# Reordering the engines' programs and PSUM banks of a Macaron block, and taking the first norm's inverse root on GpSimd

**Trace summary.** The page is one execution under the profiler, slowest core; times in us unless marked ns, Lnnn a source line. Parts: engine busy times, 40 slices in busy tenths (PEclk is TensorE's granted clock), DMA queues, the critical chain, the costliest instruction groups (busy, mean ns, idle before and its releaser), DMA issues.

```text
span 139.0 us, 3376 instructions; the slowest of 8 cores (136.5 to 139.0 us)
## 1 busy us (share of the span) xinstructions
PE 126.8 (91%) x1299; PEld 79.3 (57%) x1299; DVE 110.5 (79%) x244; ACT 70.8 (51%) x127; POOL 73.3 (53%) x88
## 2 busy tenths in 40 slices
PE   6999969989997999899999999979899999999940
PEld 2345346645565656545677867757554575556720
DVE  6985399699996797984969998779746889989840
ACT  4185615477549469768796204440444374344300
POOL 2000737924794579669669848862194632363000
PEclk9999989999999999999999999999999999999995
DMA  4799870000000000000000000000000000003031
GB/s 132 152 294 275 245 246 21 0 0 0 0 0 2 5 2 0 0 5 0 5 0 5 2 5 5 0 5 0 5 0 0 0 0 5 0 19 132 0 117 55
DMA packets 4837, 6.04 MB, mean 43 GB/s; under 512 B 464, under 2 KB 3792, under 8 KB 4816
## 3 DMA queue, kind: packets, MB, share of 16 engines
q1 hardware_dynamic: 4816, 5.77, 14.5%
HBM read 4.72 MB, written 1.05 MB: 42 GB/s over the span
## 4 chain that ended last, share of the span: by engine, by line
PE 67%; DMA 9%; DVE 7%; ACT 6%; SPq 3%; issue 3%; POOL 1%; DVEq 0%; ACTq 0%; POOLq 0%
PE ps L1242 22%; PE ps L1311 11%; PE ps L1332 11%; DMA wd<-w_down 9%; PE ps L1439 6%; PE ps L1466 6%; PE ps L1460 3%; DVE xT L858 2%; PE ps L1260 2%; PE ps L1392 2%; PE ps L1346 1%; ACT elu_e L545 1%; ACT elu_e L550 1%; SPq L304 1%; DVE wd L724 1%
## 5 line engine op out<-in xcount | busy, mean ns | idle before, releaser
L401 POOL TENSOR_TENSOR hT<-h,hT 128x512 f16<-128x512 f32 x19 | 23.6, 1245 | 34.1 <-ACT hT L527 33.7
L520 ACT ACTIVATE silu<-ps 128x512 f32<-128x512 f32 x24 | 14.3, 594 | 18.8 <-PE ps L1311 17.5
L1311 PE MATMUL ps<-xT,wg 128*128 128x512 f16 x92 | 23.8, 382 | 0.0
L1242 PE MATMUL ps<-xT,wu 128*128 128x512 f16 x92 | 23.8, 381 | 0.0
L1332 PE MATMUL ps<-wd,hT 128*128 128x256 f16 x168 | 21.6, 274 | 1.9 <-DVE wd L724 1.4
L1332 PEld LDWEIGHTS ps<-wd,hT 128*128 128x128 f16 x168 | 16.4, 98 | 8.2 <-issue 2.0
L869 DVE SCALAR_TENSOR_TENSOR h<-ps,silu 128x512 f32<-128x512 f32 x23 | 15.6, 686 | 5.2 <-PE ps L1242 3.4
L527 ACT ACTIVATE hT<-h 128x512 f16<-128x512 f32 x23 | 14.3, 626 | 8.0 <-DVE h L869 8.0
L1242 PEld LDWEIGHTS ps<-xT,wu 128*128 128x128 f16 x92 | 9.1, 98 | 9.5 <-issue 0.6
L1311 PEld LDWEIGHTS ps<-xT,wg 128*128 128x128 f16 x92 | 9.0, 98 | 8.3 <-issue 0.5
L1242 PE MATMUL ps<-xT,wqkv 128*128 128x512 f16 x48 | 11.5, 379 | 0.7 <-DVE xT L858 0.7
(11 more groups left out here) (124 smaller groups left out, 227.2 us busy)
## 6 DMA issues: line engine op xcount, KB each, us to landing
xr<-x SPq DMA_DIRECT2D x4, 256.0 KB, 7.2
wg<-w_gate SPq DMA_DIRECT2D x3, 256.0 KB, 7.1
wu<-w_up SPq DMA_DIRECT2D x3, 256.0 KB, 8.1
wd<-w_down SPq DMA_DIRECT2D x1, 768.0 KB, 12.0
wqkv<-w_qkv SPq DMA_DIRECT2D x1, 768.0 KB, 10.3
out<-xr SPq DMA_DIRECT2D x3, 256.0 KB, 2.3
wo<-w_out SPq DMA_DIRECT2D x1, 256.0 KB, 10.3
out<-xr SPq DMA_DIRECT2D x2, 128.0 KB, 3.9
```

Of the source, the lines that this page charges most:

```text
L401: nc.gpsimd.tensor_tensor(hT16[:, s // KF, s % KF, 1, :], h32[:, n % 2, :], hT16[:, s // KF, s % KF, 0, :], ALU.subtract).then_inc(h_lo_do ...
L520: nc.scalar.activation(silu[:, n % 2, :], ps[:, GATE_BANK[n], :], ACT.Silu, scale=W_SCALE / XN_UP).then_inc(silu_done, 1)
L1242: last = nc.tensor.matmul(dst, stationary, moving, start=(i == 0), stop=(i == len(terms) - 1))
L1311: last = nc.tensor.matmul(ps[:, GATE_BANK[n], :], stationary, moving, start=(i == 0), stop=(i == len(terms) - 1))
```

**Timings so far.**

- time, median of 3 runs: 140.59 us (140.26 to 140.82)
- the profiled execution's own time: 140.82 us
- its span: 139.0 us (cores 136.5 to 139.0 us)
- TensorE matmul busy: 126.8 us (91%)
- VectorE busy: 110.5 us (79%)
- GpSimd busy: 73.3 us (53%)
- ScalarE busy: 70.8 us (51%)
- DMA, mean: 43 GB/s

**Reference program.**

```python
# x: (8, 1024, 256) float32; hidden width 768; 16 heads of 16
def ffn(x):
    gate = x @ wg.T; up = x @ wu.T            # int32 weights times 1/127
    return (silu(gate) * up) @ wd.T

def attention(x):
    q, k, v = split(x @ qkv_w + qkv_b)        # heads of 16
    q = elu(q) + 1; k = elu(k) + 1
    context = q . cumsum(outer(k, v))         # causal, along the 1024 rows
    norm = q . cumsum(k)
    return (context / (norm + 1e-6)) @ out_w + out_b

x = x + 0.5 * ffn(layernorm(x))
x = x + attention(layernorm(x))
x = x + 0.5 * ffn(layernorm(x))
```

**Modification.** The layer norms' later helpers, all products and all masks stay as they are. The change reorders the calls of all four engines, moves the semaphore waits of TensorE with them, gives out the PSUM banks anew, and takes 17 warm-up products instead of 21 ahead of the first ones. The first norm's 1/sqrt was a ScalarE Sqrt, a VectorE reciprocal and one Newton step; it is now GpSimd's `pow` with exponent -0.5, one for each pair of tiles. `apply_tile`, which normalises, still uses a scalar_tensor_tensor for norms 1 and 2 and a tensor_scalar for norms 3 to 6. `decide` moves behind the last residuals. The diff, cut to its core:

```diff
-XT_BANK = ((0, 1), (0, 7), (1, 5), (3, 0), (2, 3), (4, 5))
-GATE_BANK = (2, 4, 6, 0, 4, 6, 1, 0, 7, 1, 3, 7, 5, 7, 1, 5, 6, 1, 7, 2, 5, 7, 2, 7)
-UP_BANK = (3, 5, 7, 1, 5, 4, 5, 6, 4, 5, 6, 4, 6, 2, 4, 7, 2, 6, 1, 4, 6, 1, 4, 0)
-DOWN_BANK = ((2, 3), (0, 2), (0, 3), (5, 6))
-QK_BANK = ((3, 6, 7, 1), (4, 7, 6, 4))
-RT_BANK = ((0, 1, 2, 3), (0, 1, 2, 3))
-V_BANK = ((4, 5), (6, 5))
-KT_BANK = ((2, 6), (4, 7))
-OUT_BANK = ((7, 6), (0, 3))
-ST_BANK = (5, 5)
-DEN_BANK = (5, 5)
-SC_BANK = ((0, 1, 2, 3), (0, 1, 2, 3), (0, 1, 2, 3), (0, 1, 2, 3), (0, 1, 2, 3), (0, 1, 2, 3), (0, 1, 2, 3), (4,
-    5, 6, 7))
-NUM_BANK = (7, 6, 4, 6, 4, 5, 1, 4)
-CHECK_BANK = 3
+XT_BANK = ((5, 0), (6, 3), (6, 7), (0, 5), (3, 6), (1, 0))
+GATE_BANK = (3, 7, 3, 4, 6, 2, 0, 7, 2, 6, 1, 5, 4, 1, 6, 2, 0, 3, 1, 3, 4, 7, 3, 6)
+UP_BANK = (6, 4, 6, 0, 0, 1, 6, 1, 0, 3, 0, 0, 7, 2, 5, 1, 6, 4, 6, 0, 3, 1, 0, 2)
+DOWN_BANK = ((5, 4), (3, 1), (2, 5), (1, 3))
+QK_BANK = ((5, 5, 7, 0), (4, 0, 7, 5))
+RT_BANK = ((3, 5, 7, 2), (2, 5, 4, 3))
+V_BANK = ((5, 3), (4, 6))
+KT_BANK = ((2, 3), (0, 0))
+OUT_BANK = ((2, 0), (5, 1))
+ST_BANK = (4, 0)
+DEN_BANK = (6, 0)
+SC_BANK = ((5, 6, 1, 2), (1, 2, 3, 4), (2, 3, 6, 7), (1, 2, 6, 7), (1, 2, 4, 5), (4, 5, 6, 7), (6, 7, 2, 3), (4,
+    5, 1, 2))
+NUM_BANK = (1, 5, 3, 0, 1, 6, 7, 2)
+CHECK_BANK = 5
...
-WARM = (19, 2)
+WARM = (14, 3)
...
+            nc.gpsimd.memset(minus_half[:, :], -0.5).then_inc(pool_consts_ready, 1)
...
+            def first_pow(b, i):
+                pair = slice(2 * i, 2 * i + 2)
+                pool.wait_ge(pool_consts_ready, 1)
+                pool.wait_ge(first_var, 2 * b + i + 1)
+                nc.gpsimd.tensor_tensor(rstd[:, pair], var_eps[:, pair], minus_half[:, pair],
+                                        ALU.pow).then_inc(first_rstd, 1)
...
             def program(split, b):
+                first_pow(b, 0)
+                first_pow(b, 1)
                 lo_of_h(split, b, 0)
-                if split:
-                    rest_of_constants()
                 lo_of_h(split, b, 1)
                 lo_of_h(split, b, 2)
                 pow_rstd(b, 2)
                     clear_v(0)
                 lo_of_h(split, b, 3)
...
                 lo_of_h(split, b, 8)
                 lo_of_h(split, b, 9)
+                add_b_out(b, 0)
                 lo_of_h(split, b, 10)
-                add_b_out(b, 0)
+                if split:
+                    rest_of_constants()
                 q_or_k(b, 0, 0)
-                odd_q(b, 0, 0)
+                pow_rstd(b, 4)
                 q_or_k(b, 0, 1)
-                pow_rstd(b, 4)
                 q_or_k(b, 0, 2)
                 q_or_k(b, 0, 3)
+                odd_q(b, 0, 0)
                 odd_q(b, 0, 1)
+                if split:
+                    clear_v(1)
                 q_times_kcum(b, 0, 0)
...
-            def root_of(b, i):
-
-                pair = slice(2 * i, 2 * i + 2)
-                act.wait_ge(first_var, 2 * b + i + 1)
-                nc.scalar.activation(root[:, pair], var_eps[:, pair], ACT.Sqrt).then_inc(first_root, 1)
-
...
 
-
-            def squares(own_t):
-                return nc.vector.scalar_tensor_tensor(out=square[:, own_t], in0=guess[:, own_t], scalar=-0.5,
-                                                      in1=guess[:, own_t], op0=ALU.mult, op1=ALU.mult)
-
-            def products(own_t):
-                return nc.vector.tensor_tensor(product_v[:, own_t], square[:, own_t], var_eps[:, own_t], ALU.mult)
-
-            def rstds(own_t):
-                return nc.vector.scalar_tensor_tensor(out=rstd[:, own_t], in0=product_v[:, own_t], scalar=1.5,
-                                                      in1=guess[:, own_t], op0=ALU.add, op1=ALU.mult)
...
-            def first_ln_stats(b):
-
-                a, c = slice(0, 2), slice(2, 4)
-                at = b * N_FIRST
-                dve.wait_ge(x_loaded[0][0], 16 * (b + 1))
-                nc.vector.bn_stats(stats[:, 0, :], xr[:, 0, 0, :])
-                nc.vector.bn_stats(stats[:, 1, :], xr[:, 0, 1, :]).then_inc(first_steps, 1)
+            def first_ln_stats(b, i):
+
+                pair = slice(2 * i, 2 * i + 2)
+                at = b * N_FIRST + 3 * i
+                dve.wait_ge(x_loaded[0][i], 16 * (b + 1))
+                nc.vector.bn_stats(stats[:, 2 * i, :], xr[:, 0, 2 * i, :])
+                nc.vector.bn_stats(stats[:, 2 * i + 1, :], xr[:, 0, 2 * i + 1, :]).then_inc(first_steps, 1)
                 own(first_steps, at + 1)
-                sums_of_stats(a).then_inc(first_steps, 1)
-                dve.wait_ge(x_loaded[0][1], 16 * (b + 1))
-                nc.vector.bn_stats(stats[:, 2, :], xr[:, 0, 2, :])
+                sums_of_stats(pair).then_inc(first_steps, 1)
                 own(first_steps, at + 2)
-                means(a).then_inc(first_steps, 1)
+                means(pair).then_inc(first_steps, 1)
                 own(first_steps, at + 3)
-                variances(a).then_inc(first_var, 1)
-                nc.vector.bn_stats(stats[:, 3, :], xr[:, 0, 3, :]).then_inc(first_steps, 1)
-                own(first_steps, at + 4)
-                sums_of_stats(c).then_inc(first_steps, 1)
-                dve.wait_ge(first_root, 2 * b + 1)
-                nc.vector.reciprocal(guess[:, a], root[:, a]).then_inc(first_steps, 1)
-                own(first_steps, at + 5)
-                means(c).then_inc(first_steps, 1)
-                own(first_steps, at + 6)
-                squares(a).then_inc(first_steps, 1)
-                own(first_steps, at + 7)
-                variances(c).then_inc(first_var, 1)
-                own(first_steps, at + 8)
-                products(a).then_inc(first_steps, 1)
-                own(first_steps, at + 9)
-                rstds(a).then_inc(first_rstd, 1)
-
-            def first_ln_apply(b):
-
-                c = slice(2, 4)
-                at = b * N_FIRST
-                dve.wait_ge(first_root, 2 * b + 2)
-                nc.vector.reciprocal(guess[:, c], root[:, c]).then_inc(first_steps, 1)
-                own(first_rstd, 2 * b + 1)
-                apply_tile(0, 0)
-                own(first_steps, at + 10)
-                squares(c).then_inc(first_steps, 1)
-                apply_tile(0, 1).then_inc(xn_ready, 1)
-
-            def second_ln_apply(b):
-                c = slice(2, 4)
-                own(first_steps, b * N_FIRST + N_FIRST)
-                products(c).then_inc(second_product, 1)
-                own(second_product, b + 1)
-                rstds(c).then_inc(first_rstd, 1)
-                own(first_rstd, 2 * b + 2)
-                for t in (2, 3):
+                variances(pair).then_inc(first_var, 1)
+
+            def first_ln_apply(b, i):
+
+                dve.wait_ge(first_rstd, 2 * b + i + 1)
+                for t in (2 * i, 2 * i + 1):
                     last = apply_tile(0, t)
                 last.then_inc(xn_ready, 1)
...
-                first_ln_stats(b)
-                first_ln_apply(b)
-                second_ln_apply(b)
+                first_ln_stats(b, 0)
+                first_ln_stats(b, 1)
+                first_ln_apply(b, 0)
+                first_ln_apply(b, 1)
                 if split:
                     up16(0)
                 lo_of_xt(split, b, 1, 0)
                 lo_of_xt(split, b, 1, 1)
+                if split:
+                    up16(1)
                 gate_times_up(split, b, 0)
                 if split:
-                    up16(1)
                     up16(2)
                 gate_times_up(split, b, 1)
+                gate_times_up(split, b, 2)
                 if split:
                     down16()
-                gate_times_up(split, b, 2)
                 ln_stats(b, 2)
                 gate_times_up(split, b, 3)
-                gate_times_up(split, b, 4)
                 ln_apply(b, 2, 0)
                 ln_apply(b, 2, 1)
+                gate_times_up(split, b, 4)
                 lo_of_xt(split, b, 2, 0)
                 lo_of_xt(split, b, 2, 1)
                 gate_times_up(split, b, 5)
                 if split:
                     masks()
+                gate_times_up(split, b, 6)
                 lo_of_h(split, b, 5)
-                gate_times_up(split, b, 6)
-                if split:
-                    biases()
+                if split:
+                    lo_of_w(0, wqkv, wqkv16)
+                gate_times_up(split, b, 7)
                 residual(split, b, 0, 0)
                 residual(split, b, 0, 1)
-                gate_times_up(split, b, 7)
                 ln_stats(b, 3)
...
                 lo_of_xt(split, b, 3, 1)
+                gate_times_up(split, b, 11)
                 lo_of_h(split, b, 11)
                 residual(split, b, 1, 0)
                 residual(split, b, 1, 1)
                 ln_stats(b, 4)
+                ln_apply(b, 4, 0)
                 v_bank(split, b, 0, 0)
-                if split:
-                    lo_of_w(1, wo, wo16)
```

(242 more changed lines are left out.)

192 lines of the change are left out of this document (74 added, 118 removed).

**After the run.** The kernel now needs 1.0% less time.

| | before | changed |
|---|---|---|
| median of 4 runs | 140.65 us | 139.59 us |
| ratio, 95% interval | | 0.9895 (0.987 to 0.9919) |
| the profiled execution, its span | | 139.2 us, 137.1 us |
| cores' spans in it | 136.5 to 139.0 us | 135.3 to 137.1 us |

A forecast was written before the change was run, and what follows sets the result against it. TensorE was taken to bound the kernel. Gains of 0.8 + 0.7 + 0.4 + 0.3 + 0.3 = 2.5 us, less the tail and 0.5 us of bank waits, left about 1.5 us: 139.1 us, range 137.3 to 141.1 us.

The forecast's parts named there:

- TensorE bounds the kernel: Whole kernel: TensorE multiplies for 126.8 of 139.0 us, so gain can only come out of its waits and the tail.
- 0.8 us by a gate product in the 1.4 us wait for w_down: Ahead of the first down product: one more gate product (0.86 us) fills about 0.8 us of the longest wait, 1.4 us.
- 0.7 us by the up product ahead of the projection: Ahead of the projection: an up product between transpose and projection should make the 0.7 us wait for xT vanish.
- 0.4 us from an earlier kT: TensorE's 0.6 us wait for GpSimd's kT: one ScalarE copy and one GpSimd product fewer ahead of it gain 0.4 us.
- 0.3 us net at score 7: Attention: score 7 waits 0.6 us less for normalising; second half's output 0 waits perhaps 0.3 us for a mask.
- 0.3 us from missing GpSimd: Normalising tensor_scalar, 399 to 1360 ns: an excess of 0.95 us counts only where a projection waits; 0.3 us allowed.
- Nothing from the first norm: First norm: no gain, as VectorE takes the second pair's statistics before normalising and a four-column pow took 1.02 us.
- The tail, priced by a flag 0.5 us behind the last residual: Kernel's end: the flag comes about 0.5 us behind the last residual, counted as a loss; the chain ended in VectorE's flag load.
- 0.5 us for new waits of tighter banks: TensorE's products: the new, tighter PSUM banks were expected to bring new waits costing 0.5 us.

**Why the prediction was right in direction and size, and where its steps missed.**

The main cause of the measured outcome is the reordering: the new orders of the engines' programs and the new PSUM banks let TensorE go on where it had waited. Two stretches show it, by medians over the cores at full clock, which two other chips granted. The first feed-forward layers, from the second hidden block's gate product to the first projection, fell from 31.54 to 29.70 us, and attention from its first score to the second feed-forward layer from 39.36 to 37.72 us, together 3.5 us. TensorE's idle time in them fell from 1.5 us to none and from 1.44 to 0.72 us. With the first norm's pow alone put into the kernel before, neither stretch moved by more than 0.05 us. TensorE's own order, the other engines' orders and the banks were never changed apart, so their shares are not shown.

Against it stand 0.35 us from the projection to the first score and 1.4 us in the tail. Of the tail's loss 1.0 us is the flag's: with the flag written ahead of the last two residuals the kernel took 136.04 us instead of 137.01 us, and the time from the last product to the end fell from 6.39 to 5.35 us. The other 0.35 us (5.00 us before the change) that run does not give back; it wrote the flag one residual later than the kernel before.

- **TensorE bounds the kernel.** Right. A forced idle time of 2.6 us ahead of the first down product cost 3.9 us of time: the stage grew by 2.55 us on every core, and on three by another 1.7 us at a lower clock.
- **0.8 us by a gate product in the 1.4 us wait for w_down.** Missed. The page shows the slowest core, and only that core of the eight had the wait, as its w_down landed late. The others had none, and four of them reached the projection at about the same time (45.4 to 45.7 us, it 45.5 us), since a granted clock of 0.81 cost them 2.8 us there. A second trace of the kernel before has no such wait on any core.
- **0.7 us by the up product ahead of the projection.** Right: the wait is gone. With it went 0.3 us for xn and, where a core had it, 0.5 us for a low part of h, which were not counted.
- **0.4 us from an earlier kT.** Missed. That wait fell by 0.1 us only, and a new one of 0.7 us came, for odd q. Both odd-q operations of the first half now stand behind those of k on GpSimd, where one of them had been ahead; the second of them overlaps VectorE's scans and takes 1957 ns instead of 1040. The stage from the projection to score 0 grew by 0.35 us.
- **0.3 us net at score 7.** Right in kind, mis-sized on both sides. The 0.6 us wait for the normalised chunk is gone, and so are waits of 0.2 and 0.6 us that were not counted; the new wait for the mask is 0.7 us, not 0.3. Idle time fell by 0.7 us in all. Another 0.9 us are fewer busy microseconds for the same products, which no term held. Counted from the start of one group of products to the start of the next, the projections into q, k and v and the one out of attention took 0.4 us less, the score-times-v groups 0.2 us, the transposes of xn 0.16 us: the same product takes less where another neighbour follows, as in score-times-v with 0.87 to 0.90 us ahead of denominators or key-value products and 1.01 us elsewhere. No run tried the neighbours one by one.
- **0.3 us from missing GpSimd.** Missed. The sixteen tensor_scalar of norms 3 to 6 took 7.6 us before and 7.8 us after, the longest 1358 ns, and three of them are long in both kernels. The reordering did not take them out of GpSimd's way, so no gain is to be put down to them.
- **Nothing from the first norm.** Nearly right. The stages up to the second hidden block's gate product are shorter by 0.48 us in sum, and with the first norm alone changed the ratio was 0.999 (0.995 to 1.003). A pow for two columns took 0.71 to 0.81 us.
- **The tail, priced by a flag 0.5 us behind the last residual.** Missed in size and in path. The flag does come 0.42 us behind the residual, but it costs 1.0 us. The prediction took the chain to end in VectorE's load of the flag. What follows is TensorE's branch, 3.4 to 4.5 us on every core; it began 0.4 us ahead of the last product's end before the change and 2.2 us behind it after. Before the change it hid behind the last store, which landed last on all eight cores (4.1 to 5.1 us behind the last product); now it ends about 3 us after that store.
- **0.5 us for new waits of tighter banks.** One such wait appeared, and it is the mask's 0.7 us told above: the output product got a bank that the last chunk's mask still had to read. No other new wait of TensorE is for a bank.

Terms missed on both sides came near to cancelling: 2.5 us of gain against 1.0 us of cost were forecast, 4.0 us against 1.75 us are what the stages show at full clock. There the kernel gains 2.3 us (ratio 0.9833). On the chip of the result it gains 1.1 us by the medians, and that this comes within 0.5 us of the forecast 1.5 us is in part luck. What differs in the traces is mainly the clock of the stage ahead of the first projection: 0.81 for part of it, which cost cores 4 to 7 2.8 us in the changed kernel and 0.8 to 1.6 us before, while on cores 0 to 3 the cost fell from 2.8 to 1.2 to 1.7 us. In all four executions of the changed kernel there cores 4 to 7 were the longer ones (136.8 to 138.0 us against 135.2 to 137.1 us). Of the kernel before only one execution's cores are on record, so it is not shown that the difference follows from the change.

**What to carry to other kernels.**

Read waits on all cores before you price one: the page is that of the slowest core, and a wait for a DMA may be its alone. Where every engine jumps on a flag at the end, the jump can be what ends last; write the flag early, then look at what each engine waits for at the common end, since once the jump runs beside the last stores they can be what bounds it, as here. An operation moved out of one engine's critical order can land beside an operation of another that slows it: look for the tile that is waited for next, and compare the longest duration with the median.

**What the runs showed of the hardware.**

TensorE's branch on the flag, over a float32 copy of the whole program, took 3.4 to 4.5 us on every core; the branches of the other engines took under 0.1 us. The last store landed 2.7 to 3.2 us behind the last product when the jump came after it, and 4.0 to 5.1 us behind it when the jump ran beside it.

The granted clock of 0.81 with all eight cores at work appeared on one chip of three; on the other two the same stage ran at 1.00, and the same kernel was 1.3 to 2.6 us faster there (on one of them 139.31 against 140.65 us before the change, 137.01 against 139.59 us after it).

VectorE's scalar_tensor_tensor from SBUF, which took 464 to 489 ns by itself and beside GpSimd's memsets, took up to 1495 ns once it ran beside GpSimd's two-input operations. It works the other way too: GpSimd's odd q took 1957 ns beside VectorE's scans and about 1040 ns elsewhere.

After 2.6 us without a product the clock fell to 1.2 GHz on three cores of eight, and stayed at 1.00 on the other five, with the same program and the same idle time.
